# Five attention units of the second layer moved into the first layer's last five tiles, with a second home for the queries of tile 1

## The diff under test

In each of the first layer's steps T - 5 to T - 1 one unit of query tile 0 is run, in the third pair of banks (4 and 5), which the first layer uses for the transposed probabilities; the next step's transposes wait for the unit's exponential. Steps 10 to 15 are written out instead of looped. The transition still runs 16 units: the other 11 of tile 0's first half and five of tile 1. For these the queries of tile 1 have a home of their own in the space of `xqf`, and are read ahead; those of tile 0 are read once tile 7's parts have landed in DRAM. Tile 1 is written out ahead of the second layer's loop, which starts at tile 2.

```diff
-EARLY = 16
+EARLY, AHEAD = 16, 5
-SHIFT = len(FIRST) % BUFS
+SHIFT = (len(FIRST) - AHEAD) % BUFS
-EARLY_SLOT = [0, 1, 0, 1, 0, 1, 2, 0, 1, 2, 0, 1, 2, 0, 1, 2]
+EARLY_UNITS = [(0, n) for n in range(EARLY)] + [(1, n) for n in range(AHEAD)]
+EARLY_SLOT = [2] * AHEAD + [0, 1, 0, 1, 0, 1, 2, 0, 1, 2, 0, 1, 2, 0, 1, 2]
...
+        qst1 = xqf[:, 0, 0:S // 2].bitcast(BF16).rearrange("p (h n) -> p h n", n=P)
...
-            with eng.Fori(2, T // 2) as i:
+            with eng.Fori(2, (T - AHEAD) // 2) as i:
                 for u in (0, 1):
                     step(i * 2 + u, u)
-            for t in range(T, T + lag):
+            for t in range((T - AHEAD) // 2 * 2, T + lag):
                 step(t, t % 2)
+        def unit_of(t):
+            return t - (T - AHEAD) if isinstance(t, int) and T - AHEAD <= t < T else None
...
 # sync engine
-            for t in range(T - 3):
+            for t in range(T // 2):
                 write_parts(t, t % 2)
-            sp_.wait_ge(win_ready, T)
+            sp_.wait_ge(win_ready, T // 2)
+            sp_.wait_ge(kv_done, T // 2)
-            sp_.wait_ge(scr_w[0], 48)
-            read_q(0, 0)
-            read_q(0, 1)
+            for u in (0, 1):
+                sp_.wait_ge(scr_w[u], T // 4 * 48)
+            read_q(0, 0, qst, q_in)
+            read_q(0, 1, qst, q_in)
+            for t in range(T // 2, T - 3):
+                write_parts(t, t % 2)
+            read_q(1, 0, qst1, q1_in)
+            read_q(1, 1, qst1, q1_in)
             write_parts(T - 3, 1)
             write_parts(T - 2, 0)
...
 # ScalarE, step
                     exps(t, u, 8, 12)
+                if unit_of(t) is not None:
+                    early(t, t, unit_of(t))
                 if has(t):
                     exps(t, u, 12, 16).then_inc(exp_done, 1)
...
 # VectorE, step
                     last.then_inc(rem_ready, 1)
-                early(t, T, 4)
+                if unit_of(t) is not None:
+                    early(t, t, unit_of(t))
+                early(t, T, 9)
...
                 if has(t):
                     reciprocal(t, u, 0)
...
 # TensorE, transpose_probs
                     pe.wait_ge(probs_ready, t * 4 + 2 * h + r + 1)
+                    if r == 0 and not h and unit_of(t) is not None:
+                        pe.wait_ge(l_slots, unit_of(t) + 1)
...
 # TensorE, step
                     last.then_inc(qkv_done, 1)
-                early(t, T, 4)
+                if unit_of(t) is not None:
+                    early(t, t, unit_of(t))
+                early(t, T, 9)
...
 # TensorE, ScalarE and VectorE, second layer
             attend(0, FIRST, False)
-            with pe.Fori(1, T) as t:
+            attend(1, TURNS, True)
+            with pe.Fori(2, T) as t:
                 attend(t, TURNS, True)
```

More of the change, by code:

```diff
@@ L200, in two_layers @@
         q_in = [sem("q_in0"), sem("q_in1")]
+        q1_in = [sem("q1_in0"), sem("q1_in1")]
         l_scores, l_max, l_slots = sem("l_scores"), sem("l_max"), sem("l_slots")
@@ L216, in tiles, with units @@
                 step(t, t % 2)
-            with eng.Fori(2, T // 2) as i:
+            with eng.Fori(2, (T - AHEAD) // 2) as i:
                 for u in (0, 1):
                     step(i * 2 + u, u)
-            for t in range(T, T + lag):
+            for t in range((T - AHEAD) // 2 * 2, T + lag):
                 step(t, t % 2)
+        def unit_of(t):
+            return t - (T - AHEAD) if isinstance(t, int) and T - AHEAD <= t < T else None
+        def units(t, n):
+            if isinstance(t, int) and t == 0:
+                return n + 1 if n < EARLY else n + 1 + AHEAD
+            if isinstance(t, int) and t == 1 and n < AHEAD:
+                return EARLY + n + 1
+            return t * NC + (n + 1)
         def has(t, lag=0):
@@ L296, in write_parts, with read_q @@
                                   parts[:, u, i:i + 1, 0, :].broadcast_to([P, n, P])).then_inc(scr_w[u], 16)
-            for t in range(T - 3):
+            for t in range(T // 2):
                 write_parts(t, t % 2)
             qsrc = scr_q.rearrange("j (d h) n -> (j d) h n", h=H1)
-            sp_.wait_ge(win_ready, T)
-            def read_q(t, g):
+            sp_.wait_ge(win_ready, T // 2)
+            sp_.wait_ge(kv_done, T // 2)
+            def read_q(t, g, home, landed):
                 hs = slice(g * 8, g * 8 + 8)
                 for r in GROUP:
-                    sp_.dma_start(qst[r:r + ROWS, hs, :], qsrc[:, hs, tok(t)]).then_inc(q_in[g], 16)
-            sp_.wait_ge(scr_w[0], 48)
-            read_q(0, 0)
-            read_q(0, 1)
+                    sp_.dma_start(home[r:r + ROWS, hs, :], qsrc[:, hs, tok(t)]).then_inc(landed[g], 16)
+            for u in (0, 1):
[6 more added lines that the diff above has]
+            read_q(1, 1, qst1, q1_in)
             write_parts(T - 3, 1)
@@ L332, in _, with pass_weights @@
             ov = out.rearrange("a (t p) d -> (a t) p d", p=P)
[L333 to L338, removed]
+            def pass_weights(t):
                 sp_.wait_ge(comb, t * 7)
@@ L346, in _ @@
                               x1[:, bass.ds(t - 1, 1), :].rearrange("p a d -> p (a d)")).then_inc(stored, 16)
+            pass_weights(1)
+            with sp_.Fori(2, T) as t:
+                sp_.wait_ge(l_scores, t * NC - H1 // 2)
+                read_q(t, 0, qst, q_in)
+                sp_.wait_ge(l_scores, t * NC)
+                read_q(t, 1, qst, q_in)
+                pass_weights(t)
             sp_.wait_ge(last_ready, 1)
@@ L483, in combine @@
                 n = t * 7
-                pool.wait_ge(l_slots, (t + 1) * NC)
+                pool.wait_ge(l_slots, units(t, NC - 1))
                 pool.sem_inc(tile_seen, 1)
@@ L545, in _ @@
             pool.tensor_tensor(x1[:], x1[:], outb[:, 2:3, :].broadcast_to([P, T, C]), ALU.add).then_inc(biased, 1)
-            with pool.Fori(0, T - 1) as t:
+            combine(0)
+            weigh(0)
+            add_sum(0)
+            with pool.Fori(1, T - 1) as t:
                 combine(t)
@@ L651, in exp_half @@
                 i = h * NS + c
-                act.wait_ge(l_max, t * NC + (HALVES.index(turn) + 1))
+                act.wait_ge(l_max, units(t, HALVES.index(turn)))
                 col = lambda a: a[:, bass.ds(t, 1), i:i + 1].rearrange("p a b -> p (a b)")
@@ L658, in early @@
                 if isinstance(t, int) and t == step_:
-                    for n in ns:
-                        exp_half(0, HALVES[n], 2 * EARLY_SLOT[n])
+                    for m in ns:
+                        exp_half(EARLY_UNITS[m][0], HALVES[EARLY_UNITS[m][1]], 2 * EARLY_SLOT[m])
             def step(t, u):
                 v = 1 - u
-                early(t, T, 0)
+                early(t, T, 5)
                 if has(t, 1):
@@ L682, in step @@
                     over_rms_T(2)
-                early(t, T, 1)
+                early(t, T, 6)
                 if has(t, 1):
@@ L693, in step @@
                     copy_pT(t - 1, 1)
-                early(t, T + 1, 5)
+                early(t, T + 1, 10)
                 if has(t, 2):
@@ L698, in step @@
                                    accum_out=xsum[:, bass.ds(t - 2, 1)]).then_inc(xn1T_copied, 1)
-                early(t, T, 2)
-                early(t, T + 1, 6)
+                early(t, T, 7)
+                early(t, T + 1, 11)
                 if has(t):
@@ L730, in step @@
                     exps(t, u, 12, 16).then_inc(exp_done, 1)
-                early(t, T, 3, 4)
-                early(t, T + 1, *range(7, EARLY))
+                early(t, T, 8, 9)
+                early(t, T + 1, *range(12, len(EARLY_UNITS)))
             tiles(act, step, 2)
@@ L762, in attend @@
                         copy_sum(t - 1, 2 * slot(t, p - 1))
-                    if lagged and p == 3:
+                    if lagged and p == (3 if order is TURNS and not isinstance(t, int) else AHEAD + 3):
                         combine_exp(t - 1)
@@ L769, in _ @@
             attend(0, list(enumerate(FIRST))[EARLY:], False)
-            with act.Fori(1, T) as t:
+            attend(1, list(enumerate(TURNS))[AHEAD:], True)
+            with act.Fori(2, T) as t:
                 attend(t, list(enumerate(TURNS)), True)
@@ L950, in max_half @@
                 i = h * NS + c
-                dve.wait_ge(l_scores, t * NC + (HALVES.index(turn) + 1))
+                dve.wait_ge(l_scores, units(t, HALVES.index(turn)))
                 dve.tensor_reduce(lnm[:, bass.ds(t, 1), i:i + 1].rearrange("p a b -> p (a b)"),
@@ L972, in early @@
                 if isinstance(t, int) and t == step_:
-                    for n in ns:
-                        max_half(0, HALVES[n], 2 * EARLY_SLOT[n])
+                    for m in ns:
+                        max_half(EARLY_UNITS[m][0], HALVES[EARLY_UNITS[m][1]], 2 * EARLY_SLOT[m])
             def step(t, u):
                 v = 1 - u
-                early(t, T, 0, 1)
+                early(t, T, 5, 6)
                 if has(t):
@@ L1028, in step @@
```

(75 more changed lines are left out.)

## What the kernel has to compute

```python
xn = _layernorm(x)
x = x + _L0_attn_ref(xn, ...) + _L0_ffn_ref(xn, ...)
xn = _layernorm(x)
x = x + _L1_attn_ref(xn, ...) + _L1_ffn_ref(xn, ...)

def _L1_attn_ref(x, w_in, b_in, w_out, b_out):
    x_proj = (x @ w_in.T + b_in).reshape(b, l, h, -1)
    q, k, v = jnp.split(x_proj, 3, axis=-1)
    att = jnp.einsum('blhd,bmhd->blmh', q, k) * scale
    att = jax.nn.softmax(att, axis=2)
    opt = jnp.einsum('blmh,blhd->blhd', att, v).reshape(b, l, d)
    return opt @ w_out.T + b_out
```

## The kernel as it stood

| | before |
|---|---|
| median of 3 runs | 849.05 us (847.83 to 849.18) |
| the profiled execution | 849.07 us, span 847.3 us |
| mean granted TensorE clock | 0.647 |
| PE busy | 625.5 us (74%) |
| DVE busy | 786.0 us (93%) |
| ACT busy | 776.8 us (92%) |
| POOL busy | 209.4 us (25%) |
| exponentials of the units (ACT, L654) | x512, mean 1088 ns, with a read of the sum of 197 ns each |
| maxima of the units (DVE, L952) | x512, mean 1213 ns |
| score matmuls of the units (PE, L1324) | x1024, mean 604 ns, 297.6 us busy (pairs overlap) |

### Its profile

One profiled execution on the slowest core, in us unless ns is written; L12 is line 12 of the kernel. 1 busy time (PEld: TensorE's weight loads), 2 busy tenths in 40 slices (PEclk: granted clock), 3 DMA queues, 4 the chain that ended last, 5 costly groups with the idle time before them and its releaser, 6 DMA issues.

```text
span 847.3 us, 14073 instructions
## 1 busy us (share of the span) xinstructions
PE 625.5 (74%) x3276; PEld 312.6 (37%) x3276; DVE 786.0 (93%) x1495; ACT 776.8 (92%) x1831; POOL 209.4 (25%) x312
## 2 busy tenths in 40 slices
PE   5679999999975676766667676666767666676766
PEld 4668888888751121212212121221212122121212
DVE  6788878887879999999999999999999999999997
ACT  3687887788778999999999999999999999999997
POOL 4724544554434202020120202012020201202020
PEclk9999999999985555555555555555555555555555
DMA  6000111111122100100010010001001000100100
GB/s 180 2 1 18 27 34 38 28 29 36 38 46 56 20 16 10 25 3 22 3 22 16 10 25 3 22 3 22 16 10 25 3 22 3 22 16 10 25 3 6
DMA packets 94904, 19.39 MB, mean 23 GB/s; under 512 B 85659, under 2 KB 94628, under 8 KB 94756
## 3 DMA queue, kind: packets, MB, share of 16 engines
q1 hardware_dynamic: 94884, 19.16, 10.9%
HBM read 11.68 MB, written 4.32 MB: 19 GB/s over the span
## 4 chain that ended last, share of the span: by engine, by line
ACT 39%; issue 30%; PE 23%; DVE 5%; SPq 1%; ACTq 1%; DMA 1%; POOL 0%; DVEq 0%
ACT ps L654 37%; PE ps L1254 4%; PE ps L1273 4%; PE ps L1302 4%; PE ps L1318 4%; PE ps L1285 3%; PE ps L1394 2%; DVE yTs L814 1%; PE ps L1258 1%; PE ps L1259 1%; DVE st L786 1%; PE ps L1319 0%; PE ps L1385 0%; DVE sp L910 0%; ACT fT L738 0%
## 5 line engine op out<-in xcount | busy, mean ns | idle before, releaser
L952 DVE TENSOR_REDUCE lnm<-ps 128x1024 f32 (+1 forms) x512 | 589.0, 1213 | 3.4 <-PE ps L1324 0.9
L654 ACT ACTIVATE ps<-ps,lnm 128x1024 f32<-128x1024 f32 x512 | 557.1, 1088 | 5.5 <-DVE lnm L952 3.6
L1324 PE MATMUL ps<-kst,xnT 48*128 48x512 bf16 x1024 | 297.6, 604 | 163.0 <-ACT ps L654 118.6
L1324 PEld LDWEIGHTS ps<-kst,xnT 48*128 48x128 bf16 x1024 | 51.4, 101 | 373.9 <-ACT ps L654 296.0
L654 ACT ACTIVATION_READ_ACCUMULATOR ps<-ps,lnm (+1 forms) x512 | 100.7, 197 | 0.0
L635 ACT ACTIVATE sp<-sp,z 128x128 f32<-128x128 f32 x256 | 98.7, 392 | 0.5 <-DVE z L910 0.5
L453 POOL TENSOR_TENSOR sp<-sp,z 128x512 f32<-128x512 f32 x64 | 65.2, 1039 | 104.8 <-DVE z L940 104.8
L910 DVE CUSTOM_DVE_ANT_0 sp<-ps,biasm 128x128 f32<-128x128 f32 x240 | 53.2, 287 | 9.0 <-PE ps L1273 7.4
L506 POOL TENSOR_TENSOR optT<-vT,frow 128x128 f32<-128x128 f32 x15 | 6.8, 453 | 195.3 <-DMA frow<-scr_f 195.3
L1442 PE MATMUL ps<-xkT 128*128 128x128 f32 x128 | 38.6, 459 | 18.3 <-ACT ps L654 18.2
L1431 PE MATMUL ps<-xn1T,xkT 128*128 (+1 forms) x128 | 50.8, 501 | 0.0
(11 more groups left out here) (181 smaller groups left out, 670.1 us busy)
## 6 DMA issues: line engine op xcount, KB each, us to landing
xnT<-scr_q SPq DMA_DIRECT2D x64, 96.0 KB, 2.4
kst<-parts SPq DMA_DIRECT2D x96, 32.0 KB
scr_q<-parts SPq DMA_DIRECT2D x16, 96.0 KB, 2.0
xs<-in_L_attn_x SPq DMA_DIRECT2D x4, 256.0 KB, 3.3
biasm<-in_alibi SPq DMA_DIRECT2D x1, 1024.0 KB, 5.1
scr_q<-parts SPq DMA_DIRECT2D x16, 64.0 KB, 1.8
out<-x SPq DMA_DIRECT2D x16, 64.0 KB, 1.6
frow<-scr_f SPq DMA_DIRECT2D x15, 64.0 KB
```

The source lines that it names most:

```text
L654: act.activation(bank(b, 2), bank(b, 2), ACT.Exp, bias=col(lnm), accum_out=col(lz)).then_inc(l_slots, 1)
L952: dve.tensor_reduce(lnm[:, bass.ds(t, 1), i:i + 1].rearrange("p a b -> p (a b)"), bank(b, 2), AX.X, ALU.max, negate=True).then_inc(l_max, 1)
L1324: last = pe.matmul(ps[:, b + n, :], qst[r:r + ROWS, h, :], kst[r:r + ROWS, c, h, :], start=True, stop=True)
```

## Expected

It took TensorE to set the pace in the first layer and ScalarE in the second; -5.7 + 1.5 + 2.6 - 1.0 = -2.6 us gave 846.4 us, range 842.8 to 850.0.

## On the chip

New time over old: 1.0025, so close to no change.

The changed kernel takes 851.43 us (median of 12 runs, 850.14 to 852.83) where the kernel before, run beside it, takes 849.10 us (12 runs, 847.75 to 850.62). The ratio is 1.0025, with a 95% interval of 1.0018 to 1.0032: it is slower by about 2.3 us.

What follows compares the result with a forecast made beforehand.

Steps and rivals of the forecast that it cites:

- the other large cost: First layer's filled steps: score matmuls 1.5 us in all, plus ScalarE's delay reaching TensorE, 2.6 us.
- Five units out of the second layer's loop: Second layer, paced by ScalarE: five units fewer at about 1.14 us each save 5.7 us.
- A pair of score matmuls: First layer, TensorE: one added pair costs 0.3 us in each of five tiles, 1.5 us in all.
- 0.65 us of ScalarE's delay: First layer: exponentials end about 1.15 us later; about 0.65 us reaches TensorE in four tiles, 2.6 us.
- the predicted path: First layer: later exponentials delay VectorE's reciprocal and ScalarE's copy, which feed the value matmuls; 2.6 us over four tiles.
- rival: First layer: whole unit on the serial chain via ScalarE's queue and transposes' wait; 7.5 us lost, about 850.9 us; slower 0.15.
- The wait of 2.91 us for the queries: Transition: TensorE's idle time before the first scores goes as queries come four tiles earlier; only 1 us counted.

## Review

### Why the prediction was wrong

The prediction was 846.4 us, 2.6 us faster; the kernel became 2.3 us slower. The main cause is a new wait in the second layer that the prediction did not have; the other large cost, 3.4 us in the first layer's steps, it did have, as 4.1 us. Tile 0's softmax sums go from its last exponential over GpSimd, ScalarE and two transfers through DRAM into `optT`, and the attention output in tile 1 needs `optT` at a fixed place among the units. That chain takes 22 us. Before the change its consumer came 1.4 us after the chain was done; with five units of tile 1 run ahead, only 17 instead of 22 units lie between, and TensorE stands idle for 4.09 us. ScalarE runs dry with it. Tile 1 shrank by only 1.90 us for five units fewer. With the consumer moved four units later, the wait is gone, tile 1 takes 31.91 instead of 35.15 us, and the kernel 848.82 us instead of 851.43; with ScalarE's link of the chain moved three units sooner, the wait is 1.12 us, tile 1 32.16 us and the kernel 849.94 us.

Point by point:

- **Five units out of the second layer's loop were to save 5 x 1.14 = 5.7 us: this is the step that failed.** It priced the loop by ScalarE's pace alone and did not ask what else in tile 1 keeps its own time. The saving was 37.05 - 35.15 = 1.90 us. With the wait removed it is 37.05 - 31.91 = 5.14 us, so the price of a unit was a small miss: 1.03 us against 1.14 (the 36.88 us of ScalarE over 32 units, from which it was read, make 1.15).
- **A pair of score matmuls was to add 0.3 us to each of five tiles, and 0.65 us of ScalarE's delay was to reach TensorE in the four tiles that follow a filled one: right in kind and nearly in size.** A step with a unit that follows another such step takes 13.09 us instead of 12.31, 0.78 us more, where 0.95 was forecast. The pair costs 0.12 us net and the work on ScalarE and VectorE 0.66 us: with maxima and exponentials over 8 columns instead of 1024 the step takes 12.43 us. Of the 0.66 us, 0.45 us came on the predicted path: ScalarE's exponentials end later, VectorE's reciprocal waits 1.17 instead of 0.40 us for them, and VectorE's copy behind it lets the value matmuls start 0.38 us late. The other 0.21 us lie in front of the transposes, which need the unit's banks; the prediction had that wait only in its rival. It gave no sum for its 0.65 us, so that the size fits so well is partly luck. Without the wait in tile 1 these costs leave the kernel level with the one before (ratio 0.9995, interval 0.9983 to 1.0007).
- **The wait of 2.91 us for the queries was to go, and 1 us to be gained: the wait went, and in the traces the gain came only where the clock stayed up.** With the early queries alone the kernel before takes 847.84 us, ratio 0.9985, so about 1.3 us are to be had. In the changed kernel, from the start of the last step to the end of tile 0's units took 67.31 us (222.65 to 289.96) against 66.35 before, so the last step's growth of 0.78 us was not won back. There TensorE's granted clock was 0.62 from 244 to 248 us (in the kernel before it was 0.61 from 235.0 to 239.3 us, right behind the wait). In an execution of the kernel with the later consumer, which is the same up to there and kept 1.00 in that stretch, it took 66.13 us: 66.35 + 0.78 - 66.13 = 1.00 us gained, as forecast.
- **The rival, in which the whole unit lands on each tile's serial chain (850.9 us), named nearly the right time for the wrong reason.** The steps grew by 0.78 us and not by 1.5; the time went in tile 1.

What it adds up to in the profiled executions: +3.84 us up to the end of tile 0's units, -5.14 us for five units, +3.24 us for the wait, +0.2 us in the rest: +2.1 us, which is the difference of the spans. Of the 3.84 us, 0.26 us lie ahead of the first step with a unit (which starts at 170.81 us against 170.55; their cause stays open), 2.62 us in the four such steps before the last one (0.27 in the first, 0.78 in each of the others), and 0.96 us in the last step and the transition, where the clock differs from one execution to the next. In the execution with the later consumer and the full clock the same terms make +2.63, -5.14 and +0.1 us: 2.4 us less than the profiled execution before, close to the 2.6 us forecast. That was its fastest execution; its median is level with the kernel before.

### What to carry to other kernels

When work is taken out between a producer and a consumer that are tied by a latency, not by throughput, look for every chain that used this work as its cover, and compare its length with the distance that is left: here 22 us against 17 units of about 1.1 us each, some 19 us. In this profile the chain off the critical path showed up only as idle time of an engine that had nothing else to do (13 us of GpSimd before `optT`, in each tile), which says nothing about how near the chain is to the path; the spare time between the chain's end and its consumer does. And a unit that fits into two engines' idle time still costs something if their order lets it stand in front of something that others wait for.

### What the runs showed of the hardware

Executions can differ by TensorE's clock in the transition. The two kernels with tile 0's attention output four units later and with the exponential of the gaps three units sooner are the same up to tile 1. At the same place the windows show them (granted clock in the third column from the end) at full clock, 2.4 GHz, and at half, 1.2 GHz:

```profile
244.00:248.00 4.00, 3.18 (x27) 1.88 (x23) 2.89 (x4) 3.00 (x7) 0.89 (x2) 1.00 0.36 82
```

```profile
244.00:248.00 4.00, 4.00 (x19) 2.36 (x15) 1.21 (x2) 1.20 (x3) 0.79 (x2) 0.50 0.36 82
```

Before that, TensorE had stood idle for 0.98, 1.23 and 1.52 us in turn, in both. In the first the value matmuls that follow took 1.08 us in the chain of waits, in the second 1.90; tile 0's units ended at 288.75 and 291.55 us, 2.80 us apart, and the executions took 847.09 and 850.07 us. So 2.80 of the 2.98 us between these two were there before the kernels differ; what differs in the rows is that the clock fell in one of them, behind the same three stretches of idle time. The Trainium skill, "TensorE: Matmul & The Clock Gate", Part 1, says that the count of slow matmuls at a kernel's start varies from run to run of one kernel. These two traces show such a variation in the middle of one, with 2.8 us between them.

The write of `fcol` is 8 KB, and takes a median of 10.3 us from issue to landing, where the reads of queries with 96 KB take 2.4 us. Its destination in DRAM is transposed, so that neighbouring elements do not lie side by side. The Trainium skill, "DMA: Bandwidth & Descriptors", Rules for kernel authors, says that a strided last dimension becomes one descriptor per element; the 10.3 us would fit that, but no run here tried another layout, so the cause of the 10.3 us is not shown. It is the longest link of the chain that tile 1 waited for.
